# The first layer norm made turned on VectorE, and the keys' rotation added on POOL

## The edit

Pairs 2 to 15 no longer make h1. The host passes a second, turned copy of x. VectorE takes the statistics of a pair a step earlier, from a separate buffer xn; POOL makes 1/std and -mean/std; the SyncE queue writes them to DRAM and reads them back spread over all partitions; VectorE multiplies and adds them to the turned x and so writes h1T. The four transposes, the norm and the eviction of h1T leave TensorE and ScalarE. The sum of the keys' rotation (`rotated_keys`) goes from VectorE to POOL, behind the powers of the second norm. TensorE makes the first product ahead of y, and the second norm's transposes between the two halves of `cross_out`. VectorE rotates the queries ahead of the first residual. ScalarE evicts both halves of z ahead of the second norm. The tables for the early tiles go to the end of their step, and some work of the tiles is put elsewhere in the last steps.

```diff
+            def load_stats_x(p, slot):
+                if not isinstance(p, int) or p >= 4:
+                    wait(sp, d_st[0], p - 1)
+                sp.dma_start(xn[:, slot], x_rows[bass.ds(p * GT, GT), :].rearrange("(g t) d -> t g d", g=G)
+                             ).then_inc(l_xn[slot], 16)
+            def load_turned_x(p, slot):
+                wait(sp, d_h1T, p - 3)
+                sp.dma_start(xT[:, slot].rearrange("p c n -> p (c n)"), x_turned[bass.ds(p * P, P), :]
+                             ).then_inc(l_xT[slot], 16)
+            def spread_norms(p, slot, half):
+                sp.wait_ge(g_rs[0], p + 1)
+                with nc.allow_non_contiguous_dma(reason="448 words, to be read back as one row"):
+                    sp.dma_start(row_norms[slot:slot + 1, :].rearrange("o (v g t) -> t (o v) g", v=2, g=G), rsnm[:, slot]
+                                 ).then_inc(s_norms[slot], 16)
+                sp.wait_ge(s_norms[slot], half * 16)
+                sp.dma_start(norms[:, slot].rearrange("p v n -> p (v n)"), row_norms[slot:slot + 1, :].to_broadcast([P, 2 * GT])
+                             ).then_inc(l_norms[slot], 16)
...
         @block.tensor, step
                 first_probs_T(s + 1)
-                if live(s + 2):
-                    first_transposes(s + 2)
                 cross_probs_T(s, 0)
+                first_product(s + 2, 0)
                 first_y(s + 1)
-                if live(s + 2):
-                    first_product(s + 2, 0)
                 cross_probs_T(s, 1)
-                if live(s + 2):
-                    first_product(s + 2, 1)
+                first_product(s + 2, 1)
                 cross_z(s, k)
-                if live(s + 2):
-                    first_v(s + 2)
+                first_v(s + 2)
+                cross_out(s, (0,))
                 cross_transposes(s + 1)
-                cross_out(s)
+                cross_out(s, (1,))
...
         @block.scalar, step
                 queries(s)
-                if live(s + 2):
-                    norm(s + 2, 0, k, h1, lambda g: xs[:, k, g, E:], a_h1, pe_h1T)
                 first_probs(s + 1)
                 cross_probs(s, 0)
                 evacuate(p1T[:, :, :], ps_pT, pe_pT, s + 2, pe_y, s + 1, a_pT)
-                if live(s + 2):
-                    evacuate(h1T[:, :, :, :], ps_T, pe_h1T, s + 3, pe_v, s + 2, a_h1T)
                 cross_probs(s, 1)
...
                 values_turned(s, 0)
+                values_turned(s, 1)
                 norm(s + 1, 1, 1 - k, h2, lambda g: x1[:, 1 - k, g, E:], a_h2, pe_h2T)
-                values_turned(s, 1)
...
         @block.vector
+            def normed_turned(p, slot, half):
+                dve.wait_ge(l_norms[slot], half * 16)
+                dve.wait_ge(l_xT[slot], half * 16)
+                dve.tensor_tensor(xT[:, slot], xT[:, slot],
+                                  norms[:, slot, 0:1].to_broadcast([P, HALF, GT]), ALU.mult).then_inc(d_scaledT, 1)
+                dve.wait_ge(d_scaledT, p - 1)
+                wait(dve, pe_v, p)
+                dve.tensor_tensor(h1T.rearrange("p c g t -> p c (g t)"), xT[:, slot],
+                                  norms[:, slot, 1:2].to_broadcast([P, HALF, GT]), ALU.add).then_inc(d_h1T, 1)
...
         step
-                if ends_early:
-                    early_tiles()
+                rotate(s + 2, 0)
                 first_residual(s + 1, 1 - k)
                 cross_sum(s)
                 cross_norm(s + 1, 1 - k)
                 norm_means(s + 1, 1)
+                rotate(s + 2, 1)
+                if live(s + 3):
+                    normed_turned(s + 3, 1 - k, half + 1 + k)
+                if live(s - 1):
+                    route_scale(s - 1, 1 - k)
+                if live(s + 4):
+                    first_norm(s + 4, k, (half + 2) * 16)
+                    norm_means(s + 4, 0)
                 if ends_early:
+                    early_tiles()
                     first_rows_of_tiles(0)
                     tile_tables(0, EARLY_TILES)
-                if live(s + 2):
-                    rotate(s + 2, 0)
-                    rotate(s + 2, 1)
-                    rotated_keys(s + 2)
-                if live(s - 1):
-                    route_scale(s - 1, 1 - k)
-                if live(s + 3):
-                    first_norm(s + 3, 1 - k, (half + k) * 16 + 32)
-                    norm_means(s + 3, 0)
...
         @block.gpsimd, step
-                if live(s + 2):
-                    powers(s + 2, 0, k)
+                pool.wait_ge(d_h1T, s + 1)
+                with_bias(s, k)
+                if live(s + 3):
+                    powers(s + 3, 0, 1 - k, (half + k) * 16)
                 if live(s - 1):
                     powers(s - 1, 2, 1 - k)
                 if live(s - 2):
                     row_ids(s - 2, k, 16 + (half - 1) * 16 * G)
                     scatter(s - 2, k)
+                rotated(s + 2)
                 powers(s + 1, 1, 1 - k)
-                with_bias(s, k)
-                if live(s + 2):
-                    rotated(s + 2)
+                rotated_keys(s + 2)
```

More of the change, by code:

```diff
@@ L66, in wait, with build @@
     eng.wait_ge(sem, n)
-def build(nc, x, ctxs, consts, w_self, w_value, w_fold, w_out, b_fold, b_out, w_router, w_expert, b_expert, out):
+def build(nc, x, x_turned, ctxs, consts, w_self, w_value, w_fold, w_out, b_fold, b_out, w_router, w_expert, b_expert, out):
     with ExitStack() as stack:
@@ L77, in build @@
         scratch = nc.dram_tensor("routed_rows", (SCR, ROW), F32).ap()
+        row_norms = nc.dram_tensor("row_norms", (2, 2 * GT), F32).ap()
         x_rows = x.rearrange("b t d -> (b t) d")
@@ L116, in build @@
         h1T = sb("h1T", [P, HALF, G, T])
+        xn = sb("xn", [T, 2, G, D])
+        xT = sb("xT", [P, 2, HALF, GT])
+        rsnm = sb("rsnm", [T, 2, 2, G])
+        norms = sb("norms", [P, 2, 2, GT])
         tq = sb("tq", [P, 2, HALF, GT])
@@ L163, in build @@
         nmean = [sb(f"nmean{n}", [T, G]) for n in range(3)]
-        rs = {(n, k): sb(f"rs{n}{k}", [T, G]) for n in range(2) for k in range(2)}
-        nm = {(n, k): sb(f"nm{n}{k}", [T, G]) for n in range(2) for k in range(2)}
+        rs = {(1, k): sb(f"rs1{k}", [T, G]) for k in range(2)}
+        nm = {(1, k): sb(f"nm1{k}", [T, G]) for k in range(2)}
         for k in range(2):
+            rs[0, k], nm[0, k] = rsnm[:, k, 0], rsnm[:, k, 1]
             rs[2, k], nm[2, k] = row[:, k, :, C_RSTD], row[:, k, :, C_SHIFT]
@@ L228, in build @@
         l_x = [sem(f"l_x{n}") for n in range(2)]
+        l_xn = [sem(f"l_xn{n}") for n in range(2)]
+        l_xT = [sem(f"l_xT{n}") for n in range(2)]
+        s_norms = [sem(f"s_norms{n}") for n in range(2)]
+        l_norms = [sem(f"l_norms{n}") for n in range(2)]
+        d_scaledT, d_h1T = sem("d_scaledT"), sem("d_h1T")
         l_cx = [sem(f"l_cx{n}") for n in range(2)]
@@ L249, in build @@
         d_mv = [sem(f"d_mv{n}") for n in range(3)]
-        g_const, g_q, d_kr, g_x1b, g_id = (sem(n) for n in "g_const g_q d_kr g_x1b g_id".split())
+        g_const, g_q, kr_made, g_x1b, g_id = (sem(n) for n in "g_const g_q kr_made g_x1b g_id".split())
         d_gate, g_gate, pe_warm = sem("d_gate"), sem("g_gate"), sem("pe_warm")
@@ L256, in build, with h1T_made @@
         g_rs = [sem(f"g_rs{n}") for n in range(3)]
+        def h1T_made(eng, p):
+            if isinstance(p, int) and p < 2:
+                eng.wait_ge(a_h1T, p + 1)
+            else:
+                eng.wait_ge(d_h1T, p - 1)
         def live(p):
@@ L313, in step @@
             def step(s, k, half):
-                if live(s + 1):
-                    load_ctx(s + 1, 1 - k)
+                load_ctx(s + 1, 1 - k)
+                if live(s + 4):
+                    load_stats_x(s + 4, k)
+                if live(s + 3):
+                    spread_norms(s + 3, 1 - k, half + 1 + k)
+                if live(s + 4):
+                    load_turned_x(s + 4, k)
                 if live(s + 3):
@@ L324, in step @@
                         sp.wait_ge(s_scat[n], 16 + 16 * G * (EARLY + 1) // 2)
-                    load_rows(0, EARLY_TILES // 2)
-                    load_rows(EARLY_TILES // 2, EARLY_TILES // 2)
+                    load_rows(0, RING)
             load_x(0, 0)
@@ L333, in _ @@
             sp.dma_start(wfold[:, :, :, :].rearrange("p a c m -> p (a c m)"), w_fold).then_inc(l_fold, 16)
+            load_stats_x(2, 0)
             sp.dma_start(wout[:, :, :].rearrange("p c m -> p (c m)"), w_out).then_inc(l_out, 16)
@@ L336, in _ @@
             sp.dma_start(bout[:, :], b_out.to_broadcast([T, DX])).then_inc(l_bout, 16)
+            load_turned_x(2, 0)
+            load_stats_x(3, 1)
             load_ctx(0, 0)
+            spread_norms(2, 0, 1)
+            load_turned_x(3, 1)
             load_x(2, 0)
@@ L340, in _ @@
             load_ctx(LAST, LAST % 2)
+            sp.wait_ge(pe_xs, LAST * G + 1)
+            load_rows(RING, EARLY_TILES - RING)
             sp.wait_ge(d_row, 2)
```

(82 more changed lines are left out.)

## What the kernel has to compute

```
x = x + self_attention(layernorm(x))        # 16 small per-head products for q, k, v; rotary; causal softmax
x = x + cross_attention(ctx, layernorm(x))  # one head of 256, q k v and output weights with biases
x = x + expert(layernorm(x))                # 8 experts, the best one of each row, weighted by its probability
layernorm(x) = (x - mean) / sqrt(var + 1e-5)
```

## Where the time went without the edit

| | us |
|---|---|
| median of 3 runs (316.5 to 316.88) | 316.86 |
| the profiled execution | 316.68 |
| its span | 314.9 |
| PE busy / DVE / ACT / POOL | 291.7 / 228.9 / 180.8 / 184.3 |
| one step in the middle (L424 matmuls at 158.05 and again at 172.67) | 14.62 |
| PE busy in 150 to 168 us, granted clock 1.00 | 18.00 of 18.00 |

### Profiler output for the unedited kernel

The page is one execution under the profiler, slowest core; times in us unless marked ns, Lnnn a source line. Parts: engine busy times, 40 slices in busy tenths (PEclk is TensorE's granted clock), DMA queues, the critical chain, the costliest instruction groups (busy, mean ns, idle before and its releaser), DMA issues.

```text
span 314.9 us, 7204 instructions
## 1 busy us (share of the span) xinstructions
PE 291.7 (93%) x1850; PEld 252.8 (80%) x1850; DVE 228.9 (73%) x850; ACT 180.8 (57%) x577; POOL 184.3 (59%) x351
## 2 busy tenths in 40 slices
PE   8998999999999999999999999999999997899900
PEld 8886989898989888897989898988887786678800
DVE  2473778797878888888878887888886765857730
ACT  2537566657466666666665757556656565378600
POOL 2522345565747575665756564757566564777772
PEclk9999999999999999999999999999999998899975
DMA  7854494353516252534344262615169020388220
GB/s 253 311 187 172 161 426 115 164 152 126 198 64 224 59 197 59 197 76 180 102 165 142 118 198 75 225 61 198 33 163 299 24 93 34 119 259 262 100 84 13
DMA packets 16279, 47.96 MB, mean 152 GB/s; under 512 B 2711, under 2 KB 11015, under 8 KB 13952
## 3 DMA queue, kind: packets, MB, share of 16 engines
q1 hardware_dynamic: 12464, 38.19, 36.0%
q0 software_dynamic: 3504, 8.96, 8.2%
q10 hardware_dynamic: 288, 0.54, 0.5%
HBM read 38.73 MB, written 9.38 MB: 153 GB/s over the span
## 4 chain that ended last, share of the span: by engine, by line
PE 76%; DMA 6%; issue 5%; DVE 5%; POOL 4%; ACT 2%; POOLq 1%; DVEq 0%; ACTq 0%
PE bank L453 12%; PE bank L436 11%; PE bank L471 8%; PE bank L368 7%; PE bank L424 7%; PE bank L380 5%; PE bank L390 4%; PE bank L404 4%; DMA out<-eo,eid 4%; POOL out L1333 3%; PE bank L443 3%; PE bank L359 2%; DMA routed_rows<-rowx,pos 2%; PE bank L624 2%; PE bank L413 2%
## 5 line engine op out<-in xcount | busy, mean ns | idle before, releaser
L1285 POOL TENSOR_SCALAR ve<-mv 112x2 f32<-112x2 f32 x48 | 10.8, 225 | 74.7 <-DVE mv L879 74.7
L1318 POOL DMA_INDIRECT routed_rows<-rowx,pos x32 | 32.0, 999 | 21.8 <-issue 18.7
L436 PE MATMUL bank<-cx,qt 128*112 128x375 f32 x128 | 43.0, 479 | 0.0
L1333 POOL DMA_INDIRECT out<-eo,eid x35 | 35.0, 1000 | 11.1 <-issue 6.8
L453 PEld LDWEIGHTS bank<-xpT,cx 128*128 128x128 f32 x336 | 39.7, 192 | 0.0
L453 PE MATMUL bank<-xpT,cx 128*128 128x112 f32 x336 | 39.6, 274 | 0.0
L549 PE MATMUL bank<-wexp,ehT 128*128 x140 | 37.3, 394 | 1.9 <-ACT ehT L726 1.9
L436 PEld LDWEIGHTS bank<-cx,qt 128*112 128x112 f32 x128 | 21.3, 176 | 13.4
L471 PE MATMUL bank<-wvo,zT 128*112 128x264 f32 x128 | 31.3, 386 | 0.0
L368 PE MATMUL bank<-h1T,wself 128*128 128x224 f32 x128 | 29.4, 355 | 0.3 <-ACT h1T L690 0.3
L772 ACT ACTIVATE qt<-bank,bqk 128x224 f32<-128x224 f32 x32 | 14.3, 447 | 26.2 <-PE bank L424 26.2
(11 more groups left out here) (146 smaller groups left out, 697.6 us busy)
## 6 DMA issues: line engine op xcount, KB each, us to landing
cx<-in_ctxs SPq DMA_DIRECT2D x16, 1518.0 KB, 6.3
er_rows<-routed_rows SPq DMA_DIRECT2D x35, 130.0 KB, 2.8
xs<-in_x SPq DMA_DIRECT2D x16, 224.0 KB, 2.7
wexp<-in_w_expert SPq DMA_DIRECT2D x1, 2048.0 KB, 8.5
routed_rows<-padt POOLq DMA_DIRECT2D x2, 520.0 KB, 5.3
bexp<-in_b_expert SPq DMA_DIRECT2D x1, 1024.0 KB, 10.5
wfold<-in_w_fold SPq DMA_DIRECT2D x1, 768.0 KB, 6.2
out<-eo,eid POOLq DMA_INDIRECT x35, 2.4
```

The costliest lines, as they stand in the source:

```text
L436: m = pe.matmul(ps_xs[g], qt[:, c, g], cx[:, slot, g, NAT + c * S:NAT + (c + 1) * S], start=(c == 1), stop=(c == 0))
L1318: pool.indirect_dma_start(out=scratch, out_offset=bass.IndirectOffsetOnAxis(ap=pos[:, slot, g:g + 1].bitcast(U32), axis=0), in_=row[:, slo ...
L1333: pool.indirect_dma_start(out=out_rows, out_offset=bass.IndirectOffsetOnAxis(ap=eid[:, k:k + 1], axis=0), in_=eo[:, k], in_offset=None, bo ...
```

## Forecast, written ahead of the run

TensorE was taken to bound the 14 changed steps, 14.62 us each. Growth of 0.4 to 0.8 us a step gave 5 to 11 us, less 1 to 2 returned; likeliest +5, so 322 us, range 311 to 329.

## On the chip

New time over old: 1.1817, so slower.

| | before | after |
|---|---|---|
| median, us | 316.68 (316.41 to 316.88, 4 runs) | 377.47 (371.97 to 380.11, 4 runs) |
| ratio, 95% interval | | 1.1817 (1.1715 to 1.1919) |
| mean of the runs that are compared below | 316.66 (4 runs) | 374.30 (371.97 and 376.63) |
| span of the profiled execution | 314.9 | 378.3 |
| TensorE busy | 291.7 (93%) | 308.9 (82%) |

The ratio is taken over undisturbed runs alone, while the profile of the kernel after is of a disturbed one, of 380.11 us. So its steps add up to somewhat more than the 57.6 us that lie between 374.30 and 316.66. A step is counted from the first matmul of the cross queries to the next one (before from 70.16 to 216.58 over ten steps, after from 95.64 to 278.14). Of the 63.4 us between the spans, 25.7 arose in steps 0 to 2, 36.1 in the next ten, 2.5 in step 13; the start and the end gave 0.8 back.

A forecast was written before the change was run, and what follows sets the result against it.

The forecast's parts named there:

- the sum: Over the 14 changed steps: TensorE's gains and new waits add 0.4 to 0.8 us a step, 5 to 11 us in all.
- the 0.48 us a step of the transposes: TensorE's four turns of h1: removing them wins at most 6.7 us; exponentials ending at 163.51 leave only about 0.1 a step.
- z waits 0.5 us anew for the residual x1: TensorE, y now behind the first product: z waits 0.5 us for x1 and starts about 0.4 us later than before.
- The queries slip by 0.1 to 0.4 us behind h2T: Behind z: values and h2T come about 0.4 us later; queries, with only 0.2 us of room, slip 0.1 to 0.4 us.
- A step grows by 0.4 to 0.8 us: Each of 14 changed steps: net growth 0.4 to 0.8 us, less if the assumed hand-over times are too long.
- The reordered end may return 1 to 2 us: Early tiles' tables moved to the end of their step, and reordered tiles: may return 1 to 2 us.
- the prediction's own strongest rival: Exponentials and x1 come earlier than read, no new wait, whole 0.48 us a step kept: 310 us; chance of faster 0.28.

## Looking back

### Why the prediction was wrong

The forecast was 322 us (311 to 329), slower; the kernel took 377.47 us. The direction was right, the size by far not.

- **The main cause had no term in the sum.** The norms' way through DRAM (store 448 words, wait, read them back on all partitions) was described as part of the change and taken as free. The sum had waits of TensorE alone. The two transfers held 49% of the span in the chain that ended last: in one round of 18.8 us the store took 8.85 us and the read 5.35. With the same bytes stored in 16-byte pieces, and every wait in place, the kernel took 325.68 us, so 48.6 of the 57.6 us over before (374.30 against 316.66, the means of the runs compared) belong to the store of words side by side: it landed after 7.6 us in the median against 2.3. With the words 64 bytes apart it landed after 2.4 us and the kernel took 325.83. In steps 3 to 12 the dense store took a step from 15.03 us (16-byte pieces, 76.20 to 226.45) to 18.25.
- **A slow store alone would not have done it.** Put into the kernel before, with nothing waiting, the words left steps 3 to 12 at 14.64 us each and the kernel took 323.38 us, with most of the loss in step 2. It hurts because the change makes each engine's fixed order run through the trip: statistics and powers of the next pair stand behind h1T of this one, and SyncE's queue stands still until the store has landed. Cutting VectorE's wait alone left 362.76 us; SyncE's queue then stood 14.4 us of each lap of 17.4 waiting for the store. That the words' packets stand behind the context load in one queue was not it: with that load in another queue the kernel took 376.64 us.
- **Of the 0.48 us a step of the transposes only about 0.1 is left, and z waits 0.5 us anew for the residual x1, with which it shares a bank.** Both mechanisms were right, and nearly to size. In the kernel with 16-byte pieces the stretch that had held the transposes was 0.10 us shorter (0.67 to 0.57, mean of steps 3 to 12), since TensorE now waited for the exponentials xp. From there z began 0.30 us later than before. Idle time and what ended it, in one step of that kernel:

```profile
157.11 0.51 PE L493 MATMUL bank<-cst,xp 112*128 112x112 f32 x3 [0.33 <-ACT xp L813]
...
160.43 2.75 PEld L503 LDWEIGHTS bank<-xpT,cx 128*128 128x128 f32 x24 [0.44 <-DVE x L992]
...
166.34 1.43 PEld L474 LDWEIGHTS bank<-h2T,wqk 128*128 128x128 f32 x8 [0.25 <-ACT h2T L738]
```

- **The queries slip by 0.1 to 0.4 us behind h2T.** Hardly: from z to the next queries it took 5.92 us in place of 5.82. h2T ended at 166.29, and the queries' matmuls began 0.89 us behind the start of the last ones of `cross_out`, with no idle time of TensorE between them; only the weight loads waited 0.25 us.
- **A step grows by 0.4 to 0.8 us.** With a quick store it grew from 14.64 to 15.03 us, at the lower end. With y and the residual moved ahead again on top of that, the stretch from the transposes of p to z fell from 3.90 to 3.69 us, but before, with the four transposes still in it, it was 3.70. So in either order they had only filled a wait. That kernel took 341.47 us, since POOL's second powers then came late and TensorE waited 1.38 us for h2 instead.
- **The reordered end may return 1 to 2 us.** From the last but one step's queries to the end of the span before took 83.65 us (231.25 to 314.9), with 16-byte pieces 82.8 us (241.11 to 323.9), so 0.9 us came back.
- **What the forecast of 322 us would have missed even with a quick store:** step 2 took 21.0 us in place of 14.6. In the step ahead of it the store, issued behind context, statistics and the 3 MB of expert weights and biases, took 10.2 us to let the queue go on (43.48 to 53.70), and the read 4.1 us more. TensorE then stood idle for 3.86 us, and the eight matmuls of the cross scores behind that took 5.07 us in place of 2.69, at a granted clock of 0.50, the level of 1.2 GHz, from 61.90 to 64.00. The trip thus costs something once even when the store is quick. That the 325.68 us lie near 322 is partly luck: 3.8 us came from the ten middle steps, 6.4 us from this one.
- **The range.** It began at 311 us, although the prediction's own strongest rival was 310.

### What to carry to other kernels

A small transfer to DRAM and back is priced like any other term: two landings, each under the load of its neighbours, and where the fixed orders of the engines make step n + 1's trip start behind step n's landing, the trip and the work between are the step's length. Do not store 4-byte words side by side: here pieces of 16 bytes or words 64 bytes apart landed in a third of the time. Neither of the two kernels that show this computes the right norms: the first reads the words back in another order, the second reads constants. What a right read from either layout costs was not measured, nor was starting the trip earlier, or from a queue of its own. Moving work off a full engine wins only what was not covering a wait: before counting the removed 0.48 us, ask what the next instruction waits for and when that was ready. Here its operand was ready about 0.1 us before it started, and 0.10 us was all that was won.

### What the runs showed of the hardware

- 448 words of 4 bytes side by side in DRAM landed after 7.6 us in the median (right behind a context load after 11.5 us in the kernel before, 14.6 with VectorE's wait cut), 112 pieces of 16 bytes after 2.3, 448 words 64 bytes apart after 2.4. What mattered is how such pieces lie, not how many they are. Whether the density or the step between one partition's words counts, whether the cost grows evenly between 4 and 16 pieces in 64 bytes, or which unit of memory is the one that counts, was not measured; that writes into one unit are made one after another would fit, but is argued and not shown.
- The Trainium skill ("DMA: Bandwidth & Descriptors", section "Specifications") says that transfers under 512 bytes make the DMA engine read, modify and write. By size alone the three stores, all of pieces far below that, would be alike; the runs with 2.3, 2.4 and 7.6 us differ, so the measurement adds a distinction that the rule does not make. The same page of the Trainium skill, section "Anatomy of one DMA — SWDGE (gpsimd) path", puts the fixed cost of a transfer issued from GpSimd at about 2 us, most of it the confirmation of the last write. The two quick stores, issued from SyncE, are near that (2.3 and 2.4 us); no run here splits their time.
- The dense words held up other transfers: with the words alone in the kernel before, scattered rows landed after 5.3 us in place of 2.7, the loads of x after 4.0 in place of 2.7, the context load, issued ahead of the words, after 6.5 in place of 6.3.
- TensorE's clock fell in the waits. Two stretches of the kernel after (busy time of each engine, then granted clock, DMA share, GB/s):

```profile
147.00:155.30 8.30, 4.91 (x34) 4.11 (x32) 3.53 (x11) 2.80 (x10) 2.94 (x6) 0.98 0.76 263
155.30:159.60 4.30, 4.23 (x10) 2.31 (x10) 3.17 (x19) 1.38 (x6) 2.07 (x7) 0.64 0.29 68
```

After a wait of 3.5 us the granted clock stood at 0.64 in the mean, between the levels of 1.2 and 2.4 GHz, and the eight matmuls of the cross scores took 4.26 us, against 2.69 at 1.00 in the kernel before. Here it lay off the chain, since the trip was longer; it accounts for most of the rise of TensorE's busy time from 291.7 to 308.9 us, as the 128 matmuls of the cross scores took 571 ns each in the mean in place of 479, 11.8 us in all.
